# All four key blocks of a head group's value products in one visit behind unit 4 of the next group, in place of four visits

**Trace summary.** One profiled execution on the slowest core, in us unless ns is written; L12 is line 12 of the kernel. 1 busy time (PEld: TensorE's weight loads), 2 busy tenths in 40 slices (PEclk: granted clock), 3 DMA queues, 4 the chain that ended last, 5 costly groups with the idle time before them and its releaser, 6 DMA issues.

```text
span 804.0 us, 17042 instructions
## 1 busy us (share of the span) xinstructions
PE 661.1 (82%) x5103; PEld 499.3 (62%) x5103; DVE 569.0 (71%) x2041; ACT 415.0 (52%) x931; POOL 490.3 (61%) x596
## 2 busy tenths in 40 slices
PE   1557979988958898989999989999998779988840
PEld 0447868988935565656656556565554349987840
DVE  3688779998559775777778777787766126896674
ACT  2345415665701574565655656566556466854620
POOL 3477772275126563778878788454644567777772
PEclk9769999999979899999999999999999899998975
DMA  8816677754473313032050240311302226443465
GB/s 225 257 53 159 166 195 186 165 120 104 121 196 100 68 40 88 1 97 70 20 131 18 56 111 2 93 34 36 91 1 56 69 58 177 128 109 89 107 211 175
DMA packets 89829, 84.13 MB, mean 105 GB/s; under 512 B 14561, under 2 KB 72556, under 8 KB 89580
## 3 DMA queue, kind: packets, MB, share of 16 engines
q1 hardware_dynamic: 74472, 57.51, 28.8%
q0 software_dynamic: 8800, 19.72, 8.4%
q10 hardware_dynamic: 6468, 5.83, 3.1%
HBM read 43.87 MB, written 31.13 MB: 93 GB/s over the span
## 4 chain that ended last, share of the span: by engine, by line
PE 50%; DVE 18%; DMA 7%; SPq 6%; issue 6%; POOL 5%; ACT 4%; ACTq 2%; DVEq 0%; POOLq 0%
PE bank L2373 8%; PE bank L2348 8%; PE bank L2301 8%; PE bank L2217 5%; PE bank L2203 5%; SPq L568 4%; DMA qT<-mT_zero 3%; PE pair L2144 2%; DVE mx L1853 2%; POOL y_rows L917 2%; DVE mx L1855 2%; PE pair L2396 1%; DMA y_rows<-arena 1%; PE bank L2177 1%; DVE arena L1502 1%
## 5 line engine op out<-in xcount | busy, mean ns | idle before, releaser
L1273 ACT ACTIVATE arena<-bank 128x512 f32<-128x512 f32 x320 | 186.5, 599 | 163.4 <-PE bank L2348 160.5
L948 POOL TENSOR_SCALAR_AFFINE_SELECT arena<-arena 128x256 f32<-128x256 f32 (+1 forms) x192 | 95.5, 522 | 116.5 <-ACT arena L1273 116.4
L2348 PE MATMUL bank<-qT,kZ 128*128 128x512 f32 (+3 forms) x512 | 157.6, 377 | 9.7 <-DMA qT<-mT_zero 8.3
L2301 PE MATMUL bank<-kZ,qT 128*128 128x512 f32 (+3 forms) x512 | 147.8, 357 | 19.0 <-DMA kZ<-oT 7.8
L2301 PEld LDWEIGHTS bank<-kZ,qT 128*128 128x128 f32 x512 | 87.7, 196 | 68.4 <-issue 19.2
L1208 ACT ACTIVATE arena<-bank,hidden_bias 128x128 f32<-128x128 f32 x320 | 91.5, 371 | 70.1 <-PE bank L2203 69.7
L1853 DVE TENSOR_REDUCE mx<-bank 128x1 f32<-128x512 f32 x128 | 87.4, 683 | 55.8 <-PE bank L2275 55.8
L2348 PEld LDWEIGHTS bank<-qT,kZ 128*128 128x128 f32 x512 | 85.0, 198 | 28.6 <-ACT arena L1273 12.4
L2373 PE MATMUL bank<-arena,vA 128*9 128x512 f32 (+3 forms) x1024 | 92.7, 441 | 12.0 <-issue 4.6
L2217 PE MATMUL bank<-w_rot,arena 128*128 x640 | 97.8, 290 | 3.0 <-ACT arena L1208 2.8
L858 POOL DMA_INDIRECT sums<-y_rows,y_place x56 | 55.2, 986 | 73.4 <-DMA y_rows<-arena 58.6
(11 more groups left out here) (276 smaller groups left out, 1232.3 us busy)
## 6 DMA issues: line engine op xcount, KB each, us to landing
arena<-z_rows SPq DMA_DIRECT2D x160, 66.0 KB
qT<-parts SPq DMA_DIRECT2D x42, 128.0 KB
kZ<-parts SPq DMA_DIRECT2D x168, 32.0 KB
y_rows<-arena SPq DMA_DIRECT2D x20, 264.0 KB, 3.9
kZ<-bias_k_r SPq DMA_DIRECT2D x8, 512.0 KB
beside_kZ<-y_rows SPq DMA_DIRECT2D x7, 528.0 KB, 6.7
z_rows<-in_spare SPq DMA_DIRECT2D x4, 528.0 KB, 6.2
z_rows<-in_spare SPq DMA_DIRECT2D x32, 66.0 KB
```

The costliest lines, as they stand in the source:

```text
L948: g_.affine_select(out=cut, in_=cut, compare_op=ALU.is_ge, fill=0.0, base=0, pattern=[[0, 2], [0, blocks], [1, P]], channel_multiplier=-1) ...
L1273: a_(dst, src, ACT.Exp).then_inc(exp_ok.sem, 1)
L2301: mm(outp, qT[u][:, t, query_tile * P:(query_tile + 1) * P], kZ[u][:, h, 0:keys], start=start, stop=False, skip_group_check=(kind != "full"))
L2348: return mm(outp, kZ[u][:, h, lo:lo + P], qT[u][:, t, lo:SEQ], start=start, stop=True, skip_group_check=(kind != "full"))
```

**Old kernel.**

- time, median of 3 runs (lowest, highest): 807.45 us (805.74, 809.29)
- time of the profiled execution: 805.85 us
- span of the profiled execution: 804.0 us
- busy in the span: PE, DVE, ACT, POOL: 661.1, 569.0, 415.0, 490.3 us
- exponentials L1273, first and last start: 264.7 us, 656.1 us
- value products L2373, first and last start: 274.5 us, 659.5 us
- busy in 440 to 490 us: PE, DVE, ACT, POOL: 46.42, 37.65, 28.93, 40.12 us
- granted clock of PE in 440 to 490 us: 1.00

**Reference program.**

```python
def attention(x, q_w, q_b, kv_w, kv_b, o_w, o_b):          # 16 heads of 8 columns
    q = heads(x @ q_w + q_b)
    k, v = heads(x @ kv_w + kv_b)
    att = einsum('bhqd,bhkd->bhqk', q, k) / sqrt(8) + alibi_bias
    att = softmax(where(causal, att, -inf), axis=-1)
    y = einsum('bhqk,bhkd->bhqd', att, v)
    return merge_heads(y) @ o_w + o_b

x = x + 0.5 * experts(layernorm(x))
x = x + attention(layernorm(x))
x = x + 0.5 * experts(layernorm(x))
```

**Patch.** The program's tables of unit numbers put the four visits of a group behind one unit. `AT_VALUES` gives, for each key block, the unit i of the next group behind which it is visited; `AT_LAST_VALUES` does so for the last group of a batch, in the units n of the next batch. ACT copies a group's result out at `AT_VALUES[-1] + 1`, that is behind exponential 5 in place of 8, and the last group's at `AT_LAST_O`. The rest of the diff makes the loop accept a table with equal entries.

```diff
-AT_VALUES = (2, 4, 5, 7)
+AT_VALUES = (4, 4, 4, 4)
 AT_MAXIMA, AT_MAX_T, AT_MAX = 34, 36, 36
-AT_LAST_VALUES = (1, 1, 2, 3)
-AT_LAST_O = 3
+AT_LAST_VALUES = (1, 1, 1, 1)
+AT_LAST_O = 2
...
-                    if t and i in AT_VALUES:
-                        values(b, u, t - 1, AT_VALUES.index(i))
+                    for kb in range(NT):
+                        if t and i == AT_VALUES[kb]:
+                            values(b, u, t - 1, kb)
```

**Predicted.** The prediction took TensorE to bound the attention, with ScalarE the limit in the last batch. It summed 807.45 us - 6 us (joins) + 3 us (waits for VectorE's maxima) to about 804.5 us, range 797 to 811 us.

**Effect.** The kernel now needs 0.67% more time.

| | before | after |
|---|---|---|
| median of 41 runs each | 807.47 us | 812.76 us |
| ratio, 95% interval | | 1.0067 [1.005, 1.0084] |
| time of the profiled execution | 805.85 us | 816.51 us |
| span of the profiled execution | 804.0 us | 814.8 us |
| first to last exponential (L1273), batches 0 to 7 | 391.5 us | 403.1 us |

The kernel became slower by 0.67%, 5.3 us at the medians. The execution that was profiled after the change is one of its longer ones (10.7 us over that of before), so its microseconds show where the time goes and overstate how much. The whole difference lies between the first and the last exponential.

What follows compares the result with a forecast made beforehand.

Steps and rivals of the forecast that it cites:

- TensorE sets the pace, and its clock is at 1.00: In the attention, TensorE was taken as busy for 46.42 of 50 us in the middle window, at clock 1.00.
- A join saves about 0.11 us: Key-block visits in attention: three joins save 0.33 us per group inside a batch, two save 0.22 us for the last.
- The last key block of group 2 no longer fills the wait for the DMA of the maxima: Between unit 36 and the next batch's unit 0: the fourth block leaves a 3.98 us DMA wait, cancelling that group's gain.
- About 6 us gained over seven batches: Joined visits in attention: two groups and the last one gain 0.88 us per batch, about 6 us over seven batches.
- the sum: Whole kernel: 807.45 us, less 6 us for joins, plus 3 us for waits on VectorE's maxima, about 804.5 us.
- The last batch is unchanged: Last batch of the attention: ScalarE is the limit there, so its time was taken as unchanged.
- VectorE's maxima cost 3 us more: TensorE's waits for VectorE's maxima, 5.6 us before, grow by half as much again, 3 us, mostly around unit 31.
- The strongest way to the other side: All 31 joined visits: TensorE stalls 0.5 us each, 15 us against 6 gained, ending at 816 us; slower by over 0.5%: 0.23.

**Why the prediction was wrong.**

**The main cause of the measured outcome is a collision between GpSimd and VectorE that the change set off.** Joining the four value visits let two exponentials come earlier; GpSimd's triangles of the next group therefore started 0.12 us ahead of VectorE's normalisation of a later batch instead of 0.48 us behind it. In batches 2, 3 and 4 the four operations of the normalisation then took 4.4 us in place of 1.6 us, and TensorE waited 1.6 to 1.8 us for them. (In batch 5 the triangles were ahead by the same 0.12 us and the four took 1.62 us, so more than the order decides; what, stays open.) With nothing altered but that GpSimd waits until the normalisation is done, the changed kernel took 800.79 us, 0.9924 [0.9888, 0.996] of the time of the kernel before; without it 812.76 us, 1.0067. The same wait in the kernel before altered nothing that can be measured (806.52 us, 0.9983 [0.9951, 1.0015]). The ratio of the two ratios, 0.9924 / 1.0067 = 0.986, puts the price of the collision and its sequel at about 11 us, 8 to 15 us by the two intervals (an estimate).

How that price arises can be read in batch 3, by the times between exponentials of the same number, changed kernel against the one with the wait. From the 16th to the 18th: 4.9 against 2.6 us, the collision itself. From there to the 24th: 10.6 against 8.2 us, the maxima that VectorE owes, a second, smaller collision (an operation of 0.16 us took 1.03 us), and in its last 2.8 us already a lower clock of TensorE. To the 26th: 5.7 against 3.7 us, a joined visit at the lower clock. In the rest of the batch: 18.7 against 18.8 us. TensorE had stood still for 1.83 and 1.36 us before its granted clock fell from 1.00 to 0.50, from 2.4 to 1.2 GHz, and the visit took 3.85 in place of 2.34 us; with the GpSimd wait the clock stayed at 1.00 in these batches. Such stops do not always bring it: with only group 0's visits joined, batch 2 had stops of 1.92 and 1.41 us, as far apart, and the clock stayed at 1.00. The Trainium skill (TensorE: Matmul & The Clock Gate, Part 1) has the array's clock at these two rates and lets it fall when TensorE has been idle. The trace agrees on the two levels; on the fall only in part, since TensorE was busy for 7.40 of the 9.50 us before it. The lower clock was not tried by itself; its share, about 2 of the 6.5 us by which the batch is longer and some of the 2.4 us before, is read from one batch.

Point by point:

- *TensorE sets the pace, and its clock is at 1.00.* Right for the kernel before. In the changed kernel the chain ran through VectorE for 11.8 us of batch 3, and the clock did not stay up.
- *A join saves about 0.11 us, so 0.33 us for a group inside a batch.* Right: the four visits alone took 0.97, 0.76, 0.55 and 0.34 us until the next weights load, 2.62 us together, and the joined one 2.27 us, 0.35 us less.
- *The last key block of group 2 no longer fills the wait for the DMA of the maxima, which eats that join's gain.* Not borne out: TensorE's wait for this DMA was 6.0 us before, 4.2 us after and 5.1 us with the GpSimd wait.
- *About 6 us gained over seven batches.* With the collision removed the median was 800.79 against 806.46 us, a gain of 5.7 us, near the 6 us, though the waits that the sum set at 3 us against it are still in it. As far as the trace shows, it didn't come from where the sum put it, and the nearness is luck. In the profiled execution with the GpSimd wait batches 2 to 6 took 52.0, 51.6, 51.0, 50.7 and 48.4 us against 51.6, 52.3, 51.6, 50.4 and 48.0 us before: the joins' gain is nearly eaten inside each batch. What that trace gained between the first and the last exponential, 3.1 us, is no more than the last batch gained; where the rest of the 5.7 us lies isn't shown, since that execution, at 807.52 us, was 6.7 us longer than the median.
- *The last batch is unchanged.* Wrong. It took 35.7 us in place of 39.6 us, and 36.4 us with the GpSimd wait. Before, its visit behind unit 12 blocked TensorE for 4.56 us, until GpSimd came from its indirect DMAs to the triangles; the joined visit stands two units later, and ScalarE has two more exponentials to do meanwhile. The parts of the change bear this out: with only group 0's visits joined the last batch took 37.1 us, with only the others' joined 39.3 us.
- *VectorE's maxima cost 3 us more, mostly around unit 31.* Right in kind, too small in size. The wait ahead of the last scores for the next batch grew from 0.47 us in batches 1 to 3 to between 1.4 and 1.5 us in batches 1 to 6, with and without the collision, and TensorE's waits for the maxima went from 5.6 to 13.6 us with the GpSimd wait in place, 8.0 us more where the sum had 3 us. Its waits for exponentials in the ring of two banks, which the sum left out, went from 1.1 to 6.2 us. Against these stand the joins and the wait of 4.3 us in front of the visits behind unit 12, which is gone; together they leave the middle batches where they were.
- *The strongest way to the other side: VectorE and ScalarE starve in each joined visit, 0.5 us in each of 31.* The side was right and the mechanism is not what made the kernel slower. TensorE does wait longer for both engines, as said above; but with 23 of the 31 visits joined and only group 0's left apart it waited 12.0 us for the maxima and 7.0 us for the exponentials, and the kernel took 807.05 us, ratio 0.999 [0.9947, 1.0033].

The step that failed is the one that weighed the cost, 3 us in the sum 807.45 - 6 + 3: it added up what the joined visits do to the supply of VectorE, took the durations of VectorE's operations as fixed, and left GpSimd out of the account. In its place the runs showed a collision of VectorE with GpSimd that with its sequel costs about 11 us. No term of the sum asked what becomes ready earlier when TensorE's order changes, and beside whom it then runs.

That the collision goes through a port to SBUF that both engines share was not tried by itself. The Trainium skill (SBUF — State Buffer, section "SBUF: two separate sides") describes one that either VectorE, in some of its modes, or GpSimd holds alone for a whole instruction, whichever starts first. The trace agrees that an operation of VectorE lasts until one of GpSimd ends, 2.65 us in place of 0.34 us. It differs in what is held: the operation outlasted not one GpSimd instruction but four in a row, three triangles and an addition (435.81 to 438.50 us in batch 3).

Joining only group 0's visits, which brings the collision but leaves the other groups' visits apart, took 808.8 us, ratio 1.001 [0.997, 1.0051]. Joining only the others' took 807.05 us, ratio 0.999. The two parts of the change cost nothing measurable each and 0.67% together. Their intervals reach up to 0.51% and 0.33%, so the times alone don't prove that the whole costs more than its parts; the traces suggest it, in which one part brings the collision and the other the long visit that runs into the lowered clock.

**What to carry to other kernels.**

When an order on one engine changes, list what becomes ready earlier on the other engines and what runs beside it there; here a GpSimd operation that moved by 0.6 us against a VectorE operation stretched it eightfold. A loss that sits in a few iterations, while all iterations carry the change, points to such a meeting in time, and single operations that are far longer than the median of their line show where. One wait that keeps the two apart is a cheap test, and here it turned a loss of 0.67% into a gain of 0.76%.

**What the hardware showed that was not expected.**

- An operation of VectorE was held through several GpSimd instructions that followed each other without a gap: one of 0.34 us took 2.66 us beside three triangles and an addition. In batch 0, where VectorE started 0.07 us behind a triangle, its operations were held by one GpSimd instruction each (0.44, 0.69, 0.46 and 1.37 us), and in batch 5, where it started 0.12 us behind one as in batches 2 to 4, likewise (0.38, 0.68, 0.46 and 0.34 us). What decides between the two stays open.
- Even an operation on 128x4 elements, 0.16 us alone, took 1.03 us when it started 0.04 us behind a multiplication of GpSimd that lasts 1.04 us.
- After stops of 1.83 and 1.36 us, 7 us apart, the clock was at 0.50 for 6.8 us although TensorE was busy for all of these 6.8 us; the 32 matmul records of a joined visit took 3.85 us in place of 2.34 us. With only group 0's visits joined, stops of 1.92 and 1.41 us, as far apart, left it at 1.00. What decides was not tried.
